# Extra columns between the rounds of the second product, and the turning back moved forward, in a four-layer graph kernel

**Trace summary.** One profiled execution on the slowest core, in us unless ns is written; L12 is line 12 of the kernel. 1 busy time (PEld: TensorE's weight loads), 2 busy tenths in 40 slices (PEclk: granted clock), 3 DMA queues, 4 the chain that ended last, 5 costly groups with the idle time before them and its releaser, 6 DMA issues.

```text
span 1127.5 us, 42007 instructions
## 1 busy us (share of the span) xinstructions
PE 1054.7 (94%) x16477; PEld 664.3 (59%) x16477; DVE 926.0 (82%) x1555; ACT 653.4 (58%) x1680; POOL 73.4 (7%) x139
## 2 busy tenths in 40 slices
PE   7799999999999976999999999999879899999995
PEld 5455666666666654655566666666456565655653
DVE  5988999999999965867787878787479777778786
ACT  1686878787877764323232332323267678888784
POOL 6000000000000000101010110101111100000000
PEclk9899999999999989999999999999989999999998
DMA  9999999999999405887989898897560296444301
GB/s 253 360 360 331 362 356 361 357 361 357 365 360 362 168 21 167 254 286 237 311 269 310 272 299 283 279 304 249 113 121 2 58 222 140 97 93 93 70 0 24
DMA packets 267019, 261.86 MB, mean 232 GB/s; under 512 B 26285, under 2 KB 266965, under 8 KB 266965
## 3 DMA queue, kind: packets, MB, share of 16 engines
q1 hardware_dynamic: 266144, 261.04, 76.2%
q10 hardware_dynamic: 820, 0.12, 0.1%
HBM read 232.28 MB, written 27.53 MB: 230 GB/s over the span
## 4 chain that ended last, share of the span: by engine, by line
PE 62%; DVE 28%; issue 6%; ACT 3%; DVEq 0%; DMA 0%; SPq 0%; ACTq 0%
PE ps L465 17%; DVE at L985 17%; PE ps L507 15%; PE ps L654 8%; PE ps L686 7%; PE ps L688 7%; DVE hT L993 6%; PE ps L520 4%; PE ps L444 1%; PE ps L458 1%; PE ps L491 1%; ACT work L731 1%; ACT xT L761 1%; DVE tv L1016 1%; DVE tT L979 1%
## 5 line engine op out<-in xcount | busy, mean ns | idle before, releaser
L985 DVE STREAM_TRANSPOSE at<-nat 128x1024 f32<-128x1024 f32 x390 | 447.9, 1209 | 23.0 <-PE ps L520 22.6
L465 PE MATMUL ps<-nat,ez 128*64 128x256 f32 x3200 | 359.9, 383 | 11.0 <-issue 5.7
L465 PEld LDWEIGHTS ps<-nat,ez 128*64 128x64 f32 x3200 | 231.9, 138 | 126.1 <-issue 17.3
L507 PE MATMUL ps<-at,tv 32*64 32x512 f32 x1280 | 299.2, 595 | 0.0
L507 PE MATMUL ps<-at,xT 32*64 32x512 f32 x3840 | 296.9, 594 | 0.0
L889 ACT ACTIVATE at<-ps 128x512 int16<-128x512 f32 (+1 forms) x480 | 218.3, 530 | 61.8 <-PE ps L688 61.6
L1246 DVE CAST wr<-at 128x512 fp32r<-128x512 bf16 (+1 forms) x480 | 176.6, 399 | 58.6 <-ACT at L889 37.8
L772 ACT ACTIVATE work<-at 128x1280 bf16<-128x1280 f32 x154 | 193.3, 1256 | 0.5
L507 PEld LDWEIGHTS ps<-at,xT 32*64 32x64 f32 x3840 | 122.4, 132 | 103.2 <-issue 101.8
L761 ACT ACTIVATE xT<-tv 32x128 f32<-32x128 f32 x480 | 147.5, 307 | 37.3 <-DVE tv L1122 31.7
L654 PE MATMUL ps<-wr,s 128*128 128x512 f32 (+1 forms) x480 | 133.1, 386 | 3.3 <-DVE wr L1246 3.3
(11 more groups left out here) (129 smaller groups left out, 703.2 us busy)
## 6 DMA issues: line engine op xcount, KB each, us to landing
nat<-in_adj SPq DMA_DIRECT2D x390, 512.0 KB, 7.1
mask_t<-hT SPq DMA_DIRECT2D x80, 320.0 KB, 6.8
nat<-mask_t SPq DMA_DIRECT2D x64, 320.0 KB, 6.7
at<-mask_t SPq DMA_DIRECT2D x16, 320.0 KB, 10.1
xa<-in_x SPq DMA_DIRECT2D x5, 256.0 KB, 5.1
ez<-xb SPq DMA_DIRECT2D x16, 80.0 KB, 2.2
out_x<-xa SPq DMA_DIRECT2D x16, 80.0 KB, 2.4
W<-in_L_gnn_W_u ACTq DMA_DIRECT2D x2, 16.0 KB, 3.6
```

The lines of the kernel that those rows point to most:

```text
L465: return mm(tacc[h * F:(h + 1) * F, 0:PW], ez[:, k, :], nat[:, k, :], start=opens, stop=(k >= K - 2), skip_group_check=True)
L507: last = mm(hacc[h * F:(h + 1) * F, q * BANK:(q + 1) * BANK], x_of_quadrant(par_, q, x, j), cols[:, h, :, :], start=(first and c == 0), st ...
L985: V.transpose(quad[par_][:, :, GK * grp:GK * (grp + 1), :].rearrange("p c k a -> p k c a"), nat[:, GK * grp:GK * (grp + 1), :].rearrange(" ...
```

**Old kernel.**

| what | value |
|---|---|
| median of three runs | 1131.37 us (1127.72 to 1131.78) |
| profiled execution, own time / span | 1129.17 us / 1127.5 us |
| TensorE busy | 1054.7 us, 94% of the span |
| VectorE busy | 926.0 us, 82% |
| ScalarE busy | 653.4 us, 58% |
| one transposed group (line 985) | 1209 ns, 390 times |
| one mask piece (line 993) | 1487 ns, 80 times |
| one first-product matmul record (line 465) | 383 ns, 3200 times |
| one main / extra record (lines 507 / 520) | 594 / 271 ns, 5120 each |

**Computes.**

```python
h = adj @ (adj.T @ e)                       # layer 0, first pass
out = (h - mu) * rsqrt(var + eps) * gamma + beta + res
...
out = relu(dinv * (adj.T @ z + z) + b)      # layer 1, second pass
x   = layernorm(x + out)
...
Ax  = adj @ x                               # layer 2, second pass
...
mask = (adj != 0)                           # layer 3: weights from ranks in a row
```

**Change tried.** The extra blocks, which all stood after the eighth round, are spread: block 0 after round 1, blocks 1 and 2 after round 4, 3 and 4 after round 5, 5 and 6 after round 6, block 7 after round 7. The turning back moves from round 3 to round 1, and TensorE's wait for cleared back columns from the end of the rounds to round 4. In the first pass VectorE makes `tv` ahead of the first mask piece; in panel 0 the last transposed group also comes after `tv`. The row groups of layer 3 do not differ in the diff.

```diff
-    BACK_AT = 3
+    BACK_AT = 1
+    EXTRA_AT = [1, 4, 4, 5, 5, 6, 6, 7]
...
-            def extra_adds(s, par_, first, last_panel):
-
-                for c in range(C):
+            def extra_adds(s, par_, blocks, first, last_panel):
+
+                for c in blocks:
...
                 for c in range(C):
-                    quad_adds(s, par_, c, first, False)
+                    last = quad_adds(s, par_, c, first, False)
+                    if c == BACK_AT:
+                        pe.wait_ge(tacc_clear[s], back_of + 1)
+                    blocks = [i for i in range(C) if EXTRA_AT[i] == c]
+                    if c == EXTRA_AT[1]:
+                        pe.wait_ge(back_clear[s], back_of + 1)
+                    if blocks:
+                        last = extra_adds(s, par_, blocks, first, False)
                     if c == BACK_AT:
                         back_turned(s, back_of)
-                pe.wait_ge(back_clear[s], back_of + 1)
-                extra_adds(s, par_, first, False).then_inc(quad_used[s], 1)
+                last.then_inc(quad_used[s], 1)
...
-                extra_adds(s, par_, False, True).then_inc(bank_done[s], 1)
+                extra_adds(s, par_, range(C), False, True).then_inc(bank_done[s], 1)
...
                 take(0, p)
-                turn_quads(0, p, par_, range(TAKE, NG))
-                wait_alone(dve, quad_ready[0], (p + 1) * NG)
-                masks(p, par_, 0)
+                after = NG - 1 if isinstance(p, int) and p == 0 else NG
+                turn_quads(0, p, par_, range(TAKE, after))
                 dve.wait_ge(back_done[0], p + 1)
                 if not (isinstance(p, int) and p < 2):
                     dve.wait_ge(trep_ready[0], p - 1)
                 V.tensor_reduce(tv[par_]..., back_halves, AX_X, ALU.add).then_inc(tv_ready[0], 1)
-                for m in range(1, NM):
+                turn_quads(0, p, par_, range(after, NG))
+                wait_alone(dve, quad_ready[0], (p + 1) * NG)
+                for m in range(NM):
                     masks(p, par_, m)
```

**After the run.** New time over old: 0.9955, so close to no change.

The changed kernel takes 1127.32 us (median of 20 runs, 1122.79 to 1131.33) against 1131.89 us before (20 runs, 1127.72 to 1135.79); the ratio is 0.9955, with a 95% interval of 0.9941 to 0.9970. Measured again beside other kernels it took 1128.10 us against 1131.25 us, ratio 0.9972 (0.9956 to 0.9989). The profiled executions lie closer together than the medians: 1129.17 us before, 1128.21 us after. Single executions of one kernel scatter over some 8 us, so a trace is read by stages and not by its end.

The account below looks back on a forecast made before the run. The prediction took TensorE to bound the kernel, with DMA beside it in the first pass. Gains of 1 us at the start and about 2 us at the passes' ends gave 1131.4 - 3 = 1128 us, range 1119 to 1138.

Parts of the forecast that it names:

- the 3 us expected at the ends of the passes: Starts and ends of the passes: 1 us at the start plus together about 2 us at the passes' ends.
- putting them between the rounds: Extra blocks in each panel: already at the columns' own rate (0.22 us for 128 columns), so spreading them gains nothing.
- a second limit: First pass: DMA share 1.02 stands beside TensorE, busy 335.10 of 340 us, as a limit.
- The turning back and VectorE's order: Steady panel: result about two rounds earlier, read before the first mask (1.49 us); TensorE does not wait, so worth nothing.
- One us at the start: Start: TensorE stands still 3.61 us; most of an earlier start is lost to waiting for loads, so 1 us gained.
- The end of the first pass: Last adds: VectorE's 0.91 us wait for the turning back and the mask go; both passes' ends together about 2 us.
- The end of the second pass: Last adds: VectorE's 0.91 us wait for the turning back goes; both passes' ends together about 2 us.
- The way to the other side: Long/short matmul changes and earlier wait cost 0.25 us in 40 panels, 10 us, about 1141 us; slower by over 0.5%: 0.22.

**Why the prediction was right in its time and wrong in its sum.**

The forecast was 1128 us with 1119 to 1138, and 1127.3 us was measured. The time is right, but not by the terms that were summed: of the 3 us expected at the ends of the passes the traces show 0.9 us, and 3.3 us came in the steady panels, where nothing was expected. That the two agree is luck.

**Main cause: the gap at the loop's jump, which the prediction did not see.** It said that the extra blocks already ran at the columns' rate, and expected nothing from putting them between the rounds. The first half of that holds: two blocks take 0.43 us between the rounds, as in one run. The second half is the step that failed. TensorE's loop covers two panels, and ahead of its jump back stood a run of 128 short matmul records. At the jump no weight was loaded for 0.35 us, while at the other panel it was 0.17 us. The first matmul of the next turn came 0.46 us after the loop's branch had begun, and the short matmuls left over from the turn before covered only 0.34 us of that. Behind a long round and one block 0.97 us of matmuls are left over, and the jump is hidden. Two panels fall from 36.28 to 36.07 us, and the fourteen steady panels of each pass by 1.6 and 1.7 us, 3.3 us in all. In the first pass the gain came at a DMA share of 1.01, so the loads, which the prediction had put beside TensorE as a second limit, did not hold it back. Putting all blocks back at the end, with the rest of the change kept, brought the 36.28 us back; moving them in one run ahead of the last round took two panels to 36.08 us, with the new and with the old order of the rest. So it is not the spreading as such but what stands last before the jump. The prediction read the matmul rows of one panel. The jump stood just ahead of them in the chain of the kernel before, as 0.12 us of "issue" and a first product of 8.85 us where the next panel's takes 8.78:

```profile
584.03 0.12 issue
584.15 8.85 PE ps L465 x80
...
602.27 8.78 PE ps L465 x80
```

A fetch of instructions is not behind this gap: in the kernel before no instruction packet moved between 102 and 391 us, a stretch with seven such jumps.

**Part of it is given back where code is met for the first time.** The first three second products of each pass run code that has not run before, and near the end of most of them TensorE stops for about 1 to 3 us. That this is a wait for instructions is shown twice. In all traces of two-panel loops these stops ended 1.2 to 1.6 us after a packet of the instruction queue had landed. And with a loop over six panels instead of two such stops came all through the passes, the instruction queue moved 2.16 MB instead of 0.52, and the kernel took 1229.6 us. With the blocks in one run ahead of the last round the time was 1132.2 us, 3.0 us above the kernel with them at the end, in spite of 3.1 us gained in steady panels. The changed kernel's spread order gives back less: by the medians 1.7 to 1.8 us are left of 3.3. The stops themselves differ. Summed over both starts they take 6.8 and 8.0 us with the blocks at the end, 7.9 and 9.6 us in the changed kernel, and 11.2 us with the blocks in one run ahead of the last round. Why the order matters there is only argued: behind the stop, long rounds leave more work than short blocks do. Against the kernel before, whose one trace has 10.8 us of stops, they are no longer than they were, and yet the start of the second pass takes 96.2 and 98.5 us instead of 92.7. There the changed kernel's two traces ran 6.8 us at the lower granted clock, as did the two with the blocks at the end, and that of the kernel before none; whether the change brings that or the single trace was a lucky one stays open.

**The turning back and VectorE's order** were forecast to be worth nothing in a steady panel, and that held: alone, with the blocks at the end, two panels took 36.28 us. They were forecast to bring 3 us at the ends, and alone they measured 2.6 us and 1.4 us in two comparisons, of which the second does not exclude a gain of nothing (its ratio is 0.9972 to 1.0003). The parts came out otherwise, and the traces place only 0.9 us of it at the ends:

- One us at the start: nothing came. The next first product does end 1.0 us sooner (46.7 us, before 47.7), but the copy of its result follows the first panel's after 18.11 us, before 18.07 us. VectorE's own eight transposes end that stretch in both kernels, and the prediction had looked at TensorE and the loads alone.
- The end of the first pass: from the last panel's copy to the first result leaving the banks 19.67 us instead of 20.39 us. The last adds no longer wait for the spread result, and no mask piece stands ahead of it.
- The end of the second pass: the last extra blocks do start 1.0 us sooner after the last copy (11.45 instead of 12.46 us), but most of it is lost again. The chains of the kernel before and after:

```profile
805.46 2.93 PE ps L520 x118
...
808.49 2.44 PE ps L507 x31
...
811.52 5.92 PE ps L507 x96
817.46 2.32 ACT hT L802 x8
```

```profile
803.55 3.67 PE ps L521 x128
807.22 1.72 PE ps L508 x32
...
809.52 4.47 PE ps L508 x79
813.99 0.94 issue
814.92 1.46 PE ps L508 x17
816.40 2.32 ACT hT L809 x8
```

The blocks take 3.67 instead of 2.93 us at the lower granted clock (0.50 from 804 to 806 us), but the rounds behind them make up for it (1.72 instead of 2.44 us), as in the kernel before the lower clock (0.57 from 806 to 810 us) reached into those. What loses the gain is the new stop of 0.94 us, which ends 1.6 us after an instruction packet has landed (813.35 us). From the last copy to the results leaving the banks 24.30 us remain of 24.46.

**The way to the other side**, five changes between long and short matmuls a panel at a cost of 0.25 us, did not happen: a panel without a jump takes 18.03 to 18.04 us, before 18.04 to 18.05 us.

**What to carry to other kernels.**

In a loop on TensorE, read two successive turns and the panel between them, not one: a gap at the jump shows only there, and it depends on how much work is left over when the branch begins. A run of short matmuls leaves little of it (16 records took 0.22 us here, the 16 of a long round 0.89 us), so set long ones last before a jump, and count what that costs in the first turn, whose code still has to come. Write a loop body longer only after looking at the bytes of the instruction queue.

**What the runs showed of the hardware that was not expected.**

- A loop over six panels instead of two cost 98 us: 132 packets of the instruction queue instead of 32, and stops of about 2 us in second halves through the passes. The two-panel loop ran its eighteen turns with the 32 packets of the whole program, none of them between 102 and 391 us, so it was not fetched anew in each turn.
- The jump of a loop was visible by 0.2 us behind 128 short matmul records, and not at all behind a long round, with one extra block after it or without.
- One trace of the changed kernel had the lower granted clock (0.50 in the stretch from 460 to 464 us) at the start of the second pass, where the trace of the kernel before had full clock. TensorE had stood for 2.67 us just before, in the kernel before for 0.95 us; but in the second trace of the changed kernel it stood for 2.66 us and the clock stayed full until 487 us. Over the twenty runs of the changed kernel the mean granted clock lay between 0.970 and 0.981.
